# Side work of an attention kernel in half batches, through the exponentials' single banks

## The edit

Side work is cut into pieces of half a batch (4 tiles, 512 columns). The pieces no longer take slots of the score ring `SA`, which now holds scores alone, but places in the order of the three single banks `SB`, between the exponentials; `b_order` lists them. Pieces stand at every fourth block, w counting blocks from the group's first unit. The denominators are turned and inverted in one piece of their own ahead of the sums. The first group starts three units earlier. GpSimd's passes are put in other units, one split of q or k to a unit instead of two. For the layer between the attentions, the norm of a norm is computed from the statistics of the first (`normalise_twice`), so one set of statistics and one pass before the transposition are gone; the plain norm that the residual needs is made later (`y_normed`).

```diff
-        FIRST = (1, H + 1, 2 * H + 1)
+        FIRST = (-2, H + 1, 2 * H + 1)
         LATE = 3 * H + 1
+        PIECES = 2
+        PT = TB // PIECES
+        PW = PT * P
+        STEP = TB // PIECES
+        def at_piece(w, first):
+            i, r = divmod(w - first, STEP)
+            return i if r == 0 and 0 <= i < PIECES else None
         def beside(n, kb):
             for k, first in enumerate(FIRST):
-                p = n - first
-                if k and p == 0 and kb in (3, 6):
-                    return "natural", 2 * (k - 1) + (kb == 6)
-                if p == 4 and kb == 6:
-                    return "turn", k
-                if p == 5 and kb == 1:
-                    return "qk", 2 * k
-                if p == 5 and kb == 3:
-                    return "v", k
-                if p == 5 and kb == 5:
-                    return "qk", 2 * k + 1
...
+                w = QB * (n - first) + kb
+                if k:
+                    if w == 3:
+                        return "dens", k - 1
+                    i = at_piece(w, 5)
+                    if i is not None:
+                        return "natural", PIECES * (k - 1) + i
+                i = at_piece(w, 45)
+                if i is not None:
+                    return "turn", PIECES * k + i
+                for half in range(2):
+                    i = at_piece(w, 53 + STEP * half * PIECES)
+                    if i is not None:
+                        return "qk", PIECES * (2 * k + half) + i
+                i = at_piece(w, 69)
+                if i is not None:
+                    return "v", PIECES * k + i
...
-        ring_order = [("block", QB * m + qb) for m in range(2) for qb in range(QB)]
+        b_order = [("max", 0)]
         for n in range(NU):
             for kb in range(QB):
-                if n + 2 < NU:
-                    ring_order.append(("block", QB * (n + 2) + kb))
-                if beside(n, kb):
-                    ring_order.append(beside(n, kb))
...
+                b_order += [("exp", 2 * (QB * n + kb)), ("exp", 2 * (QB * n + kb) + 1)]
+                if kb == MAX_AT and n + 1 < NU:
+                    b_order.append(("max", n + 1))
                 if beside(n, kb):
-                    ring_order.append(beside(n, kb))
...
+        def b_bank(what):
+            return SB[b_place[what] % 3]
...
+            def normalise_twice(k, b, src, dst):
+
+                ts = tiles(b)
+                rstd_of(k, b)
+                chain(nc.gpsimd.tensor_scalar(rstd_twice[:, ts], meanvar[:, ts, 1], 1.0 + EPS, EPS * EPS, ALU.mult, ALU.add))
+                chain(nc.gpsimd.tensor_tensor(rstd_twice[:, ts], rstd_twice[:, ts], halves[:], ALU.pow))
+                apply(k, b, rstd_twice, src, dst)
...
                 for k, first in enumerate(FIRST):
                     p = n - first
-                    if k and p == 1:
-                        normalise(3 * k - 1, k - 1, norm, norm)
-                        add_to_x(3 * k - 1, k - 1)
+                    b = (1, 0, 1)[k]
+                    if k and p == 2:
+                        normalise(LN_A[k], b, norm, norm)
                     if k and p == 3:
-                        normalise(3 * k, k - 1, x_res, y_res)
-                    if p == 4:
+                        add_to_x(LN_A[k], b)
+                    if p == 5:
                         if k:
-                            normalise(3 * k + 1, k - 1, y_res, norm)
+                            normalise_twice(LN_X[k], b, x_res, norm)
                         else:
-                            normalise(1, 1, x_res, norm)
-                    if p in (6, 7):
-                        for s in range(2):
-                            split_parts(k + 1, p - 6, s)
-                if n == LATE + 2:
-                    normalise(8, 0, y_res, norm)
+                            normalise(LN_X[k], b, x_res, norm)
+                    if 7 <= p < 11:
+                        split_parts(k + 1, (p - 7) // 2, (p - 7) % 2)
+                    if k and p == 12:
+                        apply(None, b, rstd, x_res, y_res)
+                        pool.sem_inc(y_normed, 1)
+                if n == LATE + 5:
+                    normalise(LN_LATE, 0, y_res, norm)
...
-                    if n == first + 7:
+                    if n == first + 9:
                         store_parts(k + 1, 0)
-                    if n == first + 8:
+                    if n == first + 11:
                         store_parts(k + 1, 1)
```

More of the change, by code:

```diff
@@ L223, in sandwich_kernel @@
         ln_shift = sem("ln_shift")
-        ln_done = [sem(f"ln{k}_done") for k in range(12)]
+        ln_done = [sem(f"ln{k}_done") for k in range(10)]
         first_tp = sem("first_tp")
@@ new lines, in beside @@
+                i = at_piece(w, 69)
+                if i is not None:
+                    return "v", PIECES * k + i
+            w = QB * (n - LATE) + kb
+            if w == 3:
+                return "dens", 2
+            i = at_piece(w, 5)
+            if i is not None:
+                return "natural", 2 * PIECES + i
+            for t, start in ((3, 13), (4, 45)):
+                i = at_piece(w, start)
+                if i is not None:
+                    return "turn", PIECES * t + i
@@ L339, in sandwich_kernel, with b_free @@
                 if beside(n, kb):
-                    ring_order.append(beside(n, kb))
[L341 to L348, removed]
+                    b_order.append(beside(n, kb))
+        b_place = {what: i for i, what in enumerate(b_order)}
+        def b_bank(what):
+            return SB[b_place[what] % 3]
+        def b_free(what):
+            i = b_place[what] - 3
@@ L349, in ring_free @@
             if i < 0:
                 return None
[L351 to L380, removed]
+            kind, k = b_order[i]
+            done = {"exp": exp_done, "max": max_copied, "dens": natural_recip, "natural": natural_done, "turn": turned,
+                    "qk": qk_copied, "v": v_copied, "proj": proj_added, "gate": gate_added}[kind]
@@ L382, in tiles, with max_t, exp_no, sa_slot @@
+            return done, k + 1 + (2 if kind == "v" else 0)
+        def max_t(n):
+            return b_bank(("max", n))[0:3 * QB, 0:P // 2].bitcast(bf16)
+        def exp_no(n, kb, f):
+            return 2 * (QB * n + kb) + f
+        def sa_slot(i):
+            return SA[i % 2]
+        LN_A = (None, 2, 4)
+        LN_X = (1, 3, 5)
+        LN_LATE, LN_TAIL, LN_OUT = 6, 7, 8
         def tiles(b):
@@ L588, in rstd_of, with apply @@
                 nc.gpsimd.tensor_tensor(rstd[:, ts], rstd[:, ts], halves[:, 0:n], ALU.pow).then_inc(ln_rstd, 1)
+            def apply(k, b, scale, src, dst):
+                for t in range(b * TB, (b + 1) * TB):
+                    ins = nc.gpsimd.tensor_scalar(dst[:, t, :], src[:, t, :], meanvar[:, t, 0:1], scale[:, t:t + 1],
+                                                  ALU.subtract, ALU.mult)
+                    if k is not None:
+                        ins.then_inc(ln_done[k], 1)
             def normalise(k, b, src, dst):
@@ L592, in normalise @@
                 pool.wait_ge(ln_rstd, k + 1)
-                for t in range(b * TB, (b + 1) * TB):
-                    nc.gpsimd.tensor_scalar(dst[:, t, :], src[:, t, :], meanvar[:, t, 0:1], rstd[:, t:t + 1],
-                                            ALU.subtract, ALU.mult).then_inc(ln_done[k], 1)
+                apply(k, b, rstd, src, dst)
+            def normalise_twice(k, b, src, dst):
[4 more added lines that the diff above has]
+                apply(k, b, rstd_twice, src, dst)
             rstd_of(0, 0)
@@ L775, in maxima_out @@
                 nc.scalar.copy(max_rows[:, n % 2, :], src).then_inc(max_copied, 1)
[L777 to L804, removed]
+            def turn_out(i):
+                t, q = i // PIECES, i % PIECES
+                act.wait_ge(turned_mm, i + 1)
+                dst, src = feat_b[:, q * PW:(q + 1) * PW], b_bank(("turn", i))[:, 0:PW]
+                if t in (0, 3):
+                    nc.scalar.copy(dst, src).then_inc(turned, 1)
+                else:
+                    par = 2 if t == 4 else 0
+                    act.wait_ge(weights_loaded, 16 * 8)
+                    nc.scalar.activation(dst, src, ACT.Identity, scale=ln_par[:, par:par + 1],
+                                         bias=ln_par[:, par + 1:par + 2]).then_inc(turned, 1)
@@ new lines, in qk_out, with v_out @@
+            def qk_out(i):
+                k, c, s = i // (2 * PIECES), (i // 2) % PIECES, i % 2
+                gi, col = c * PW // N, c * PW % N
+                act.wait_ge(qk_mm, i + 1)
+                act.wait_ge(part_lo, 4 * k + 2 * gi + s + 1)
+                nc.scalar.activation(rest[:, gi, s, col:col + PW], b_bank(("qk", i))[:, 0:PW], ACT.Copy,
+                                     scale=(1.0 if s else SCALE)).then_inc(qk_copied, 1)
+            def v_out(i):
+                k, q = i // PIECES, i % PIECES
```

(157 more changed lines are left out.)

126 lines of the change are left out of this document (53 added, 73 removed).

## The computation

```python
# x: 2 batches x 1024 tokens x 128; 16 heads of 8; a sandwich of two layers
x = x + layernorm(attention0(layernorm(x)))       # 16 heads, position bias added to the logits
h = layernorm(x)
h = h + attention1(layernorm(h) * w1 + b1) @ w_proj   # 16 heads, no bias
h = h + moe(layernorm(h) * w2 + b2)               # top-1 of 8 experts, gelu
out = x + layernorm(h)
```

## Where the time went without the edit

| what | before |
|---|---|
| measured time, median of 3 (lowest to highest) | 975.05 us (971.11 to 975.51) |
| profiled execution's own time | 976.09 us |
| its span | 974.3 us |
| TensorE products busy | 833.8 us (86%) |
| VectorE busy | 709.6 us (73%) |
| ScalarE busy | 626.3 us (64%) |
| GpSimd busy | 243.9 us (25%) |
| mean granted TensorE clock | 0.928 |

### Its profile

One profiled execution on the slowest core, in us unless ns is written; L12 is line 12 of the kernel. 1 busy time (PEld: TensorE's weight loads), 2 busy tenths in 40 slices (PEclk: granted clock), 3 DMA queues, 4 the chain that ended last, 5 costly groups with the idle time before them and its releaser, 6 DMA issues.

```text
span 974.3 us, 22607 instructions
## 1 busy us (share of the span) xinstructions
PE 833.8 (86%) x8987; PEld 317.3 (33%) x8987; DVE 709.6 (73%) x1133; ACT 626.3 (64%) x1227; POOL 243.9 (25%) x543
## 2 busy tenths in 40 slices
PE   4289999999989899999997889899889999646680
PEld 2023333333333333333321232222323222236670
DVE  5387866777768767777787859899777997155344
ACT  6037766777756667777776779899667999401121
POOL 5010044300004444200004616011040101005663
PEclk9569999999999999999998899999989999867896
DMA  3745453655554344653132233422212220101123
GB/s 100 202 141 168 158 154 121 196 172 161 172 169 143 123 144 121 193 181 123 52 97 67 84 84 111 119 64 76 67 42 66 70 67 24 36 22 31 46 41 94
DMA packets 69438, 104.82 MB, mean 108 GB/s; under 512 B 15814, under 2 KB 45958, under 8 KB 69334
## 3 DMA queue, kind: packets, MB, share of 16 engines
q1 hardware_dynamic: 63254, 68.90, 24.9%
q10 hardware_dynamic: 4608, 31.46, 9.2%
q0 software_dynamic: 1472, 3.02, 1.3%
HBM read 84.23 MB, written 19.01 MB: 106 GB/s over the span
## 4 chain that ended last, share of the span: by engine, by line
PE 58%; DVE 11%; POOL 9%; DMA 5%; SPq 5%; ACT 5%; issue 4%; another core or an unknown queue 1%; POOLq 0%; DVEq 0%; ACTq 0%
PE bank L1183 18%; PE bank L1208 14%; PE bank L1215 11%; PE bank L1162 7%; ACT prob_mem L820 4%; POOL norm L594 3%; DVE no_use L909 3%; DVE unit_max L912 3%; DVE stats L858 2%; PE bank L1374 2%; PE bank L1365 2%; POOL rstd L588 2%; DMA prob_mem<-unit_sums 2%; PE bank L1134 1%; POOL y_res L594 1%
## 5 line engine op out<-in xcount | busy, mean ns | idle before, releaser
L820 ACT ACTIVATE prob_mem<-bank 128x512 f32<-128x512 f32 x1024 | 557.2, 599 | 164.1 <-PE bank L1215 123.5
L909 DVE CUSTOM_DVE_ANT_0 no_use<-bank,w_moe 128x1024 bf16<-128x1024 f32 x256 | 311.6, 1223 | 109.8 <-PE bank L1162 109.7
L1162 PE MATMUL bank<-k_rows,q_rows 56*128 56x512 bf16 x1024 | 320.3, 398 | 29.3 <-DMA k_rows<-k_parts 18.0
L1208 PE MATMUL bank<-q_rows,k_rows 59*128 59x512 bf16 x1024 | 329.4, 391 | 7.3 <-DMA q_rows<-maxima_rows 3.5
L1183 PE MATMUL bank<-prob_mem,v_ring 128*32 128x256 f32 x4096 | 324.3, 391 | 7.2 <-issue 6.1
L912 DVE TENSOR_REDUCE unit_max<-bank 128x1 f32<-128x1024 f32 x256 | 297.3, 1218 | 39.5 <-PE bank L1162 37.6
L630 POOL CAST max_parts<-unit_max 128x8 bf16<-128x8 f32 x64 | 12.2, 191 | 589.5 <-DVE unit_max L909 327.5
L1215 PE MATMUL bank<-skew_mem,flip 96*32 96x512 bf16 x2048 | 159.6, 389 | 0.0
L1208 PEld LDWEIGHTS bank<-q_rows,k_rows 59*128 59x128 bf16 x1024 | 80.6, 94 | 239.2 <-issue 125.2
L1183 PEld LDWEIGHTS bank<-prob_mem,v_ring 128*32 128x32 f32 x4096 | 102.9, 110 | 168.2 <-ACT prob_mem L820 64.6
L1162 PEld LDWEIGHTS bank<-k_rows,q_rows 56*128 56x128 bf16 x1024 | 76.0, 94 | 41.9 <-issue 19.3
(11 more groups left out here) (166 smaller groups left out, 506.6 us busy)
## 6 DMA issues: line engine op xcount, KB each, us to landing
w_moe<-bias_rows ACTq DMA_DIRECT2D x32, 960.0 KB, 5.6
q_rows<-q_parts SPq DMA_DIRECT2D x256, 48.0 KB
k_rows<-k_parts SPq DMA_DIRECT2D x128, 96.0 KB
skew_mem<-bias_parts SPq DMA_DIRECT2D x32, 378.0 KB, 4.4
unit_sums<-o_ring SPq DMA_DIRECT2D x64, 128.0 KB, 2.1
w_moe<-in_L_ffn_w_dram SPq DMA_DIRECT2D x16, 256.0 KB, 3.1
q_parts<-prob_mem SPq DMA_DIRECT2D x8, 384.0 KB, 3.1
k_parts<-prob_mem SPq DMA_DIRECT2D x24, 128.0 KB, 2.6
```

The source lines that it names most:

```text
L820: nc.scalar.activation(prob[:, kb, half * N:(half + 1) * N], b_bank(entry(n, kb, half)), ACT.Exp).then_inc(exp_done, 1)
L909: nc.vector.tensor_tensor_reduce(out=no_use[:, qb % 2, :], in0=scores, in1=bias, scale=1.0, scalar=LEAST, op0=ALU.add, op1=ALU.max, accum_ ...
L1162: return nc.tensor.matmul(place[:, f, :], q_rows[rows, m % SLOTS, qb * P:(qb + 1) * P], k_rows[rows, m % SLOTS, f * N:(f + 1) * N], start= ...
L1208: return nc.tensor.matmul(b_bank(entry(n, kb, f)), k_rows[rows, n % SLOTS, kb * P:(kb + 1) * P], q_rows[rows, n % SLOTS, f * N:(f + 1) * N ...
```

## On the chip

Faster: a run takes 2.9% less time than it did.

The kernel after takes 946.1 us, median of 4 (945.05 to 947.44), against 975.28 us before in the same series: a ratio of 0.9711 (95% interval 0.968 to 0.9742). That is 28 us less by the ratio and 29 by the medians. The profiled execution took 947.07 us, its span is 945.3 us.

The account below looks back on a forecast made before the run. In the second stage no engine has room and TensorE waits, mostly for the score ring and GpSimd. Gains of 14 us (units 33 to 48), 7 (late group) and 5 (first stage) make 26: 975 - 26 = 949 us, range 932 to 968.

Parts of the forecast that it names:

- a list of four: Claimed effects: side results leave the maxima's slots; one bank per piece; a pass and statistics dropped; a unit between other passes.
- the second stage leaves no engine room: Second stage: no engine has room; TensorE busy 58.78 of 70 us in 520 to 590, waiting mostly for other engines.
- this group's products take at most 10 us of TensorE: Second stage, units 33 to 48: about 40 products of a size where eight take 2.00 us; they stay.
- The 14 us of waiting that were to go in this group: Units 33 to 48: two thirds of 21 us of waiting and slow clock were to go.
- The late group's 7: Late group of side work: about half as large as the group before it, so 7 us gained.
- The first stage's 5: Two groups in the first stage, TensorE busy 99% of most stretches: 5 us gained together.
- The change takes side results out of the two slots that the maxima need, so VectorE's maxima run on: Score ring: side results free two slots, so VectorE's maxima continue; no size of its own given.
- It drops one 6.26 us pass and eight of the statistics from the dependent chain: Norms of the side work: one GpSimd pass of 6.26 us and eight statistics leave the chain of waits.
- Puts a unit between the others: GpSimd's remaining passes: a unit is put between them; no size of its own given.
- The wait of TensorE for the loaded sums: Loading of sums: 15.3 us in four waits stays, since the first piece still comes in block 3.
- the rest of the waiting turns into waits for a single bank: Units 33 to 48: what remains of the 21 us after 14 go becomes single-bank waits, ScalarE being nearly full.
- The way to 1,000 us: Exponentials' ring: ten pieces a group stall 2 us or more; four groups cost 80, save about 50; slower had chance 0.06.

## Review

### Why the prediction was right, and where its steps were not

The time was forecast at 949 us (932 to 968) with a chance of 0.88 for faster; it is 946.1 us, against 975.28 before.

The main cause of the gain is the place of GpSimd's passes in its own order and the distance to those who wait for them. The kernel before, with its whole pieces, its score ring and its separate norms, and only the passes and the statistics, turns and products that follow them spaced, takes 949.27 us (ratio 0.9748, against 0.9711 for the whole change): 25 of the 28 us. The forecast had this cause too, but gave it the last place in a list of four, and the time came near partly by luck, as the sizes below show.

- That the second stage leaves no engine room, that a group of side work cost 33.8 us there over undisturbed units of 9.26, and that waits and the slow clock were the larger part of it: right. TensorE waited 5.0 us for GpSimd's split, 3.5 for maxima, 2.0 for loaded sums and 1.5 for a norm between 483 and 600 us, and the clock was 0.90 from 520 to 590. The group costs 21.2 us now.
- That this group's products take at most 10 us of TensorE: 9.6 us in the trace before and 10.0 after, but by luck. The forecast took eight matmuls to cost 2.00 us, and the row gives that for sixteen; against that, the eight for q and k, 512 columns wide, took 4.3 and 4.5 us.
- The 14 us of waiting that were to go in this group: 12.9 measured (units 33 to 48, 182.5 to 169.6). The late group's 7: 8.1. The first stage's 5: 1.9. There one unit with a wait (19) fell from 14.9 to the undisturbed 12.5 us. The turn, q, k and v took 8.7 us over undisturbed units before (units 21 and 22) and 7.9 after, in halves (units 22 to 25). The first group gave nothing: units 1 to 16 took 208.4 us before and 209.2 after.
- "The change takes side results out of the two slots that the maxima need, so VectorE's maxima run on": this step failed. With the half pieces put back into the score ring's slots the kernel took 948.36 us, 2.3 more. The maxima had stopped for another reason: TensorE waited for the split of the maxima (11.1 us in three waits before, none after), or VectorE stood in its order for GpSimd's pass, once for 2.7 us in the kernel before, and TensorE waited 2.9 for the maximum behind it:

```profile
DVE stats L858 <- POOL y_res L594: 2.7, 1, 2.7
```

- "It drops one 6.26 us pass and eight of the statistics from the dependent chain": true, but worth nothing here. With the norm of a norm computed from its own statistics, spaced, the kernel took 945.67 us. The extra pass, in a unit of its own, was not on that trace's chain.
- "Puts a unit between the others", named last, was nearly the whole. With the first norm and its addition put into one unit again in the kernel after, and the statistics 8 blocks sooner, it took 953.77 us: VectorE stood 5.37 us. With the late norm of the kernel after taken up two units sooner, while its statistics were still to come, it took 956.5 us: TensorE stood 8.8 us for the maxima behind it, though the norm's reader was as far away as before. In the kernel before, the one line that moves this norm a unit later brought unit 52 from 15.5 to 9.26 us.
- The wait of TensorE for the loaded sums was to stay at 15.3 us: 15.2.
- That the rest of the waiting turns into waits for a single bank: not seen in TensorE's waits. What is left of the group, by units, is 6.8 us where the sums are loaded, divided and turned, 1.7 where the statistics lie, 5.7 in unit 38 with the first half of the transposition, and 7.3 in the three units of q, k and v, about 1.2 for each half piece. Two waits are in it: 1.9 us for loaded sums, and 2.5 for the merged norm, whose pass starts behind two powers in the unit of its reader; with its own statistics and one power it was 0.6.
- The way to 1,000 us, ten pieces of a group that stall the exponentials' banks for 2 us each, did not come about. Its own sum, 975 + 80 - 50, would have been 1,005.
- The sum left out what comes after the loop, which took 6.1 us less in the two traces. The granted clock differs there. The experts' part by windows of 15 us in the trace of before:

```profile
910.60:925.60 15.00, 10.59 (x68) 10.03 (x68) 5.34 (x14) 2.46 (x5) 9.14 (x9) 0.77 0.15 45
925.60:940.60 15.00, 13.09 (x97) 12.48 (x98) 7.68 (x19) 3.72 (x7) 10.80 (x10) 0.89 0.22 39
```

and after:

```profile
887.70:902.70 15.00, 11.26 (x93) 10.31 (x93) 7.39 (x17) 2.98 (x5) 11.65 (x12) 1.00 0.16 45
902.70:917.70 15.00, 11.62 (x94) 10.48 (x93) 7.87 (x17) 3.58 (x6) 11.65 (x12) 1.00 0.32 54
```

The part runs once with dips of the clock to 0.77 and 0.89 and once at full clock. The chain of before also has waits there that the profile puts down to another core or an unknown queue (17.3% of 895 to 945 us), and that of after has none; whether they or the clock came first is not shown. The code behind the loop isn't what decides it: the kernel before with one line moved has the code of before there, and took 127.0 us. Why before's trace was slower there stays open, and so does whether its other executions were. So errors nearly cancelled: 3 us too many for the loop, nearly all in the first stage, and 6 us behind it that the sum didn't have.

The waits cost more than their length. In the kernel before, after a stand of 3.55 us for the split of the maxima, TensorE's matmuls took 0.60 us instead of 0.39 for some 6 us; 6.2 us went for one such wait in a unit of 9.26. The Trainium skill ("TensorE: Matmul & The Clock Gate", What's actually happening) has the clock set by how busy TensorE has been; the clock of 0.78 in that unit and 1.00 in the undisturbed ones agrees: it fell with the stand, and in the 6 us behind it was 0.50.

### What to carry to other kernels

Where a helper engine does long side passes and also a small step that the main loop needs in every round, look at that engine's own order first: a pass that it takes up before its inputs are there holds the small step back, wherever the pass's reader stands. Take up each pass at a point where its inputs are surely ready, one to a round, and put its reader far enough behind for all that the helper does in between: here a reader in the same round, three blocks behind, waited 2.5 us when two powers stood in front of the pass and 0.6 with one. Try this spacing alone before changing buffers, piece sizes or arithmetic; here it was nearly all of the gain.

### What the runs showed that was not expected

- A wait of 3.55 us for the maxima made a unit 6.2 us longer, and one of 8.8 us made it 10.1 longer, as the clock's lower level came with it (0.78 and 0.75 on average in those stretches).
- The part after the loop differs by up to 6.6 us between traces with the same code there (133.65 and 127.01 us), and the granted clock differs with it.
- Side pieces cost about the same once nobody waits for GpSimd: whole in the score ring, or in halves in the single banks (11.2 and 11.4 us for turn, q, k and v). Halves in the score ring took 2.3 us more for the whole kernel, within noise.
